# Two image blocks in a row (linear attention, then a selective scan): a written-out program, its side work placed by tables, and the scan in skewed halves

### Which function is being tuned?

```python
x = x + L0(_gn(x))      # group norm of 4 channels, then block 0
x = x + L1(_gn(x))      # group norm, then block 1
# L0: q, k, v, o = four 128x128 products of x; q, k = elu + 1; a softmax over the points
#     weighs k; q and k are rotated by sin/cos; kv = k^T v by head; res = q kv / (q . mean k)
#     lepe = depthwise 5x5 convolution of v;  out = w_proj (res + lepe) * o
# L1: layer norm, the 128 channels as 4 sequences of 32; each: xz = x W_in, causal convolution
#     of 4 taps, silu; dt, B, C = products of it; delta = softplus(dt W_dt + b)
    def step(h, inp):
        u_t, d_t, B_t, C_t = inp
        h = jnp.exp(d_t[:, :, None] * A) * h + (d_t * u_t)[:, :, None] * B_t[:, None, :]
        y = jnp.einsum('nds,ns->nd', h, C_t)
        return (h, y)
# y * silu(z), W_out, skip, layer norm, a 128x128 product
```

### Which lines change?

The steps and their instructions stay, except where said here; their order changes on all engines. `periods`, its loop and the numbers in the chains go. `program` writes all eight batches out, and a table per engine gives each step of each chain of each batch its place: below 100 ahead of the first unit, then 100 + 4 * unit + side. SP's order is one list.

```diff
-
-            work = [chain(b, j), 0, None if places is None else iter(places)]
+            next(work[0], None)
+            work[1] = next(work[2], IDLE)
+        def begin(chain, b, places):
+            work = [chain(b, b % 2), 0, iter(places)]
+        def program(chains, places, unit, finish):
+
+            works = [begin(chain, b, steps) for chain in chains for b, steps in places[chain.__name__].items()]
+            segment(works, START - 1)
+                    seg = iter(range(START + SIDES * (GROUPS * b + g), START + SIDES * (GROUPS * b + g + 1)))
+                    unit(b, b % 2, g, lambda: segment(works, next(seg)))
             finish()
-            run([begin(back, B - 1, 1)], 0, SEGMENTS)
+            segment(works, IDLE - 2)
...
-        LAG = 1
-        LEAD = 2
```

```diff
+            def loads(b, j):
+                for k in range(SG):
+                    for which, (copies, sem) in enumerate(((Bs[k], "b_copied"), (Cs[k], "c_copied"))):
+                        if (b, k, which) == (0, 0, 0):
+                            continue
+                        yield
+                        sp.wait_ge(S("bc_out"), 16 * (b + 1))
+                        if b > 0:
+                            sp.wait_ge(S(("b_ready", "hc_ready")[which]), GROUPS * (b - 1) + SG + k + 1)
+                        rows = bc_dram[j, which, SG * k:SG * k + SG]
+                        sp.dma_start(copies[:], rows.unsqueeze(0).broadcast_to([DD, SG, 4 * T])).then_inc(
+                            S(f"{sem}_{k}"), 16)
+                sp.wait_ge(S("delta_out"), 16 * 2 * (b + 1))
+                wait(sp, "decay_ready", GROUPS * (b - 2) + SG * (kg + 1))
...
+                "loads": {
+                    0: (3, 4, 4.5, 5.5, 6, 7, 8.5,),
+                    1: (12, 13, 13.5, 14, 14.5, 15.5, 16, 17,),
...
                 "tail": {
-                    1: (102.938, 110.562, 123,),
```

```diff
             def front(b, j):
-                yield 0
+
+                if b == 0:
+                    yield
+                    pe.wait_ge(S("xg0_ready"), b + 1)
+                    project(F1[:, T:2 * T], 2).then_inc(S("v_done"), 1)
+                yield
                 pe.wait_ge(S("xg0_ready"), b + 1)
                 wait(pe, "kvm_ready", b)
                 for i in range(2):
-                    last = mm(F0[:, T * i:T * i + T], wt("wqkvo", C * i, C), xg0[:], start=True, stop=True)
+                    last = project(F0[:, T * i:T * i + T], i)
                 last.then_inc(S("qk_done"), 1)
-                yield 8
-                pe.wait_ge(S("q_ready"), b + 1)
+                yield
+                if b == 0:
+                    project(BIN[:, 0, 0:T], 3).then_inc(S("o_done"), 1)
+                else:
+                    pe.wait_ge(S("q_ready"), b + 1)
+                    pe.wait_ge(S("k_ready"), b + 1)
+                    project(F0[:, 0:T], 2)
+                    project(F0[:, T:2 * T], 3).then_inc(S("o_done"), 1)
+
+                yield
+                pe.wait_ge(S("mq_ready"), b + 1)
                 pe.wait_ge(S("k_ready"), b + 1)
-                for i in range(2):
-                    last = mm(F0[:, T * i:T * i + T], wt("wqkvo", C * (2 + i), C), xg0[:], start=True, stop=True)
-                last.then_inc(S("vo_done"), 1)
-
-                yield 14
-                pe.wait_ge(S("mq_ready"), b + 1)
-                pe.wait_ge(S("o_ready"), b + 1)
+                if b > 0:
+                    pe.wait_ge(S("o_ready"), b + 1)
                 mm(F0[:, 0:T], Mq[:], kraw[:], start=True, stop=True).then_inc(S("eff_done"), 1)
...
-                    yield (22, 25, 25, 26, 27, 28, 28, 29)[n]
+                    if n % 2 == 0:
+                        yield
...
-                yield 28
-                pe.wait_ge(S("zs_ready"), b + 1)
+                yield
+                pe.wait_ge(S("bc_ready"), b + 1)
+                for half in range(2):
+                    rows = slice(2 * DS * half, 2 * DS * half + 2 * DS)
+                    last = mm(BIN[:, half, :], wt("pickb")[rows], bc[rows, :], start=True, stop=True)
+                last.then_inc(S("b0_done"), 1)
+                yield
+                pe.wait_ge(S("z_copied"), 1)
+                pe.wait_ge(S("rl_ready"), 1)
                 pe.wait_ge(S("delta_ready"), b + 1)
                 for half, bank in enumerate((Y, F2)):
                     last = mm(bank[:], wt("pick")[DI * half:DI * half + DD], delta[DI * half:DI * half + DD, :],
                               start=True, stop=True)
                 last.then_inc(S("delta_bc"), 1)
+            def feed(b, j):
+
+                for kg in range(2):
+                    for half in range(2):
+                        yield
+                        pe.wait_ge(S("du_ready"), b + 1)
+                        wait(pe, ("b_half", "b_ready")[half], GROUPS * b + SG * kg)
+                        if b == 0 and kg == 0:
+                            pe.wait_ge(S("xs_ready"), 1)
+                        p0 = DI * half + DD * kg
+                        mm(DU[:, half, :], wt("pick")[p0:p0 + DD], du[j][p0:p0 + DD, :], start=True,
+                           stop=True).then_inc(S(f"du_bc_{half}"), 1)
...
+                    pe.wait_ge(S("hc_ready"), u + 1)
+                if u == 0:
                     pe.wait_ge(S("decay_ready"), SG)
                 last.then_inc(S("y_summed"), 1)
-
-            def start():
-                broadcast_du(0, 0, 0)
-
-            def unit(b, j, g, side, more):
-
-                side()
-                if g == SG - 1:
-                    broadcast_du(b, j, 1)
-                elif g == GROUPS - 1 and more:
-                    broadcast_du(b + 1, 1 - j, 0)
                 side()
                 side()
-                if g >= LAG:
-                    collect(b, j, g - LAG)
-                elif not isinstance(b, int) or b > 0:
-                    collect(b - 1, 1 - j, GROUPS + g - LAG)
-                side()
...
+                "feed": {
+                    0: (20, 22.5, 30, 102,),
+                    1: (118.1, 118.4, 130.07, 134.2,),
...
+                    1: (28.5, 29.5, 30.5, 102.2,),
```

```diff
+                if b == 0:
+                    yield
+                    pad(b, F1[:, T:2 * T])
...
+                if b == 1:
+                    act.wait_ge(S("z_copied"), 1)
+                    af(flat(zs[0][:]), flat(zs[0][:]), ACT.Silu).then_inc(S("zs_ready"), 1)
                 act.wait_ge(S("xp_done"), b + 1)
-                wait(act, "y2_ready", b - 1)
-                af(flat(zs[j][:]), F2[:], ACT.Silu).then_inc(S("zs_ready"), 1)
+                af(flat(zs[b % 3][:]), F2[:], ACT.Silu).then_inc(S("zs_ready"), 1)
...
+                yield
+                act.wait_ge(S("z_done"), 1)
+                nc.scalar.copy(flat(zs[0][:]), Y[:]).then_inc(S("z_copied"), 1)
+                yield
+                act.wait_ge(S("b0_done"), 1)
+                for half in range(2):
+                    nc.scalar.copy(halves(Bs[0], half), BIN[:, half, :]).then_inc(S("b0_ready"), 1)
+                yield
+                multiply_skip(b, j)
...
+            def unit(b, j, g, side):
+                side()
+                side()
+                decay(b, j, g)
+                side()
+                side()
```

```diff
+            def bin_half(b, g, half):
+
                 u = GROUPS * b + g
-                first = GROUPS * (B - HALVED)
...
+                dve.wait_ge(S(f"du_bc_{half}"), 2 * b + g // SG + 1)
+                if u == 0:
+                    dve.wait_ge(S("b0_ready"), half + 1)
+                elif g < SG:
+                    dve.wait_ge(S(f"b_copied_{g}"), 16 * (b + (g > 0)))
+                wait(dve, ("h_half", "h_ready")[half], u)
+                v.tensor_tensor(BIN[:, half, :], DU[:, half, :], halves(Bs[g % SG], half), ALU.mult).then_inc(
+                    S(("b_half", "b_ready")[half]), 1)
+
+            def scan_half(u, half):
+
+                dve.wait_ge(S(("b_half", "b_ready")[half]), u + 1)
+                dve.wait_ge(S("decay_ready"), u + 1)
+                wait(dve, "y_summed", u - 3)
+                v.tensor_tensor_scan(halves(hst[u % 4], half), flat(dec[u % 4][:, 2 * half:2 * half + 2, :]),
+                                     BIN[:, half, :], 0.0, ALU.mult, ALU.add).then_inc(
+                                         S(("h_half", "h_ready")[half]), 1)
+
+            def unit(b, j, g, side):
+                u = GROUPS * b + g
+                bin_half(b, g, 0)
...
+                if u > 0:
+                    scan_half(u - 1, 1)
...
+                scan_half(u, 0)
                 side()
+                bin_half(b, g, 1)
                 side()
+
+            def finish():
+                u = GROUPS * B - 1
+                scan_half(u, 1)
+                dve.wait_ge(S("h_ready"), u + 1)
+                part = halves(hst[u % 4], 1)
+                v.tensor_tensor(part, part, halves(Cs[u % SG], 1), ALU.mult).then_inc(S("hc_last"), 1)
...
+                "front": {
```

(7 more changed lines are left out.)

719 lines of the change are left out of this document (361 added, 358 removed), and 37 rows, old and new, of the table places.

### Where does the old version spend its time?

One profiled execution on the slowest core, in us unless ns is written; L12 is line 12 of the kernel. 1 busy time (PEld: TensorE's weight loads), 2 busy tenths in 40 slices (PEclk: granted clock), 3 DMA queues, 4 the chain that ended last, 5 costly groups with the idle time before them and its releaser, 6 DMA issues.

```text
span 364.0 us, 5551 instructions
## 1 busy us (share of the span) xinstructions
PE 273.2 (75%) x1882; PEld 130.7 (36%) x1882; DVE 272.0 (75%) x334; ACT 218.2 (60%) x408; POOL 201.7 (55%) x135
## 2 busy tenths in 40 slices
PE   1596894899594866987998669878966776965763
PEld 1264552344232333533453235325522211421321
DVE  1632156999212599787999897979999988999992
ACT  2334777563843798359775985697667637552211
POOL 0030302576250279827875797377758666876760
PEclk9999898569788799898799999988999756585598
DMA  7230409730159907782689177908881792197000
GB/s 254 97 90 14 104 16 339 287 88 24 45 127 273 354 34 192 248 306 80 161 292 333 38 206 251 338 27 236 252 307 43 255 309 102 54 331 251 0 14 14
DMA packets 27075, 61.73 MB, mean 170 GB/s; under 512 B 2992, under 2 KB 14896, under 8 KB 27056
## 3 DMA queue, kind: packets, MB, share of 16 engines
q1 hardware_dynamic: 26768, 60.88, 52.6%
q10 hardware_dynamic: 288, 0.61, 0.5%
HBM read 54.62 MB, written 6.86 MB: 169 GB/s over the span
## 4 chain that ended last, share of the span: by engine, by line
PE 30%; DVE 20%; DMA 16%; POOL 9%; issue 9%; ACT 9%; SPq 6%; POOLq 0%; DVEq 0%; ACTq 0%
DVE hst L1190 7%; PE F L430 6%; POOL hst L958 6%; DMA V<-v_scratch 6%; PE DB L554 3%; DVE DB L1165 3%; DMA bc_scratch<-bc 3%; PE Y L581 3%; DVE hst L1177 3%; DVE DB L1161 3%; DMA Cs<-bc_scratch 2%; SPq L253 2%; PE F L408 2%; DVE hst L1180 2%; SPq L229 2%
## 5 line engine op out<-in xcount | busy, mean ns | idle before, releaser
L958 POOL TENSOR_TENSOR hst<-hst,Cs 128x1024 f32<-128x1024 f32 x48 | 113.3, 2361 | 87.9 <-DVE hst L1190 87.9
L1190 DVE TENSOR_TENSOR_SCAN hst<-dec,DB 128x1024 f32<-128x1024 f32 x48 | 109.6, 2283 | 4.4 <-ACT dec L841 3.4
L841 ACT ACTIVATE dec<-dlt,negA 128x1020 f32<-128x1020 f32 x60 | 67.6, 1142 | 17.8 <-DVE hst L1180 9.8
L1165 DVE TENSOR_TENSOR DB<-DB,Bs 128x1024 f32<-128x1024 f32 x48 | 59.0, 1228 | 10.9 <-PE DB L554 5.7
L581 PE MATMUL Y<-hst,CCs 128*32 128x256 f32 x512 | 52.0, 453 | 10.8 <-POOL hst L955 7.0
L955 POOL TENSOR_TENSOR hst<-hst,Cs 128x512 f32<-128x512 f32 x31 | 38.7, 1269 | 15.8 <-DVE hst L1177 15.7
L430 PE MATMUL F<-V,wpatch 128*32 128x256 f32 x512 | 34.8, 395 | 5.0 <-DMA V<-v_scratch 5.0
L581 PEld LDWEIGHTS Y<-hst,CCs 128*32 128x32 f32 x512 | 15.0, 120 | 48.1 <-issue 25.7
L554 PE MATMUL DB<-du,CCs 32*128 32x512 f32 x64 | 24.7, 855 | 4.7 <-DVE DB L1161 4.0
L909 POOL TENSOR_TENSOR tq<-QK,W0s 128x512 f32<-128x512 f32 x8 | 9.0, 1124 | 34.4 <-DVE QK L1071 34.4
L430 PEld LDWEIGHTS F<-V,wpatch 128*32 128x32 f32 x512 | 14.8, 110 | 20.5 <-DMA V<-v_scratch 6.7
(11 more groups left out here) (175 smaller groups left out, 507.9 us busy)
## 6 DMA issues: line engine op xcount, KB each, us to landing
Bs<-bc_scratch SPq DMA_DIRECT2D x32, 512.0 KB, 6.0
Cs<-bc_scratch SPq DMA_DIRECT2D x32, 512.0 KB, 6.9
dlt<-delta_scratch SPq DMA_DIRECT2D x15, 512.0 KB, 5.9
V<-v_scratch SPq DMA_DIRECT2D x32, 200.0 KB, 3.9
XN<-xn_scratch SPq DMA_DIRECT2D x28, 128.0 KB, 3.4
delta_scratch<-delta SPq DMA_DIRECT2D x16, 128.0 KB, 4.2
v_scratch<-vpad SPq DMA_DIRECT2D x8, 211.5 KB, 2.1
bc_scratch<-bc SPq DMA_DIRECT2D x8, 128.0 KB
```

The lines of the kernel that those rows point to most:

```text
L841: af(dec[g % 4][:, :, 1:T], dlt[2 * j + g // SG][:, :, 1:T], ACT.Exp, scale=negA[:, g:g + 1]).then_inc(S("decay_ready"), 1)
L958: tt(hst[g % 4][:], hst[g % 4][:], Cs[g % SG][:], ALU.mult).then_inc(S("hc_ready"), 1)
L1165: v.tensor_tensor(flat(BIN), flat(DU), Bs[g % SG][:], ALU.mult).then_inc(S("b_ready"), 1)
L1190: v.tensor_tensor_scan(hst[g % 4][:], flat(dec[g % 4][:]), flat(BIN), 0.0, ALU.mult, ALU.add).then_inc(S("h_ready"), 1)
```

### What were the times without the change?

| | us |
|---|---|
| median of 3 runs | 365.04 |
| lowest, highest | 363.38, 365.83 |
| span of the profiled execution | 364.0 |
| DVE busy in it | 272.0 (75%) |
| PE, ACT, POOL busy | 273.2, 218.2, 201.7 |

### What happened to the run time?

The kernel now needs 4.5% less time.

| | time, us (median, lowest to highest) | runs |
|---|---|---|
| before | 365.44 (363.38 to 367.67) | 4 |
| changed | 349.97 (345.39 to 354.01) | 4 |

The ratio is 0.955 (95% interval 0.943 to 0.967). A repetition on another chip gave 0.966 (0.956 to 0.977), 353.57 us. The forecast was 336.6 us with a range of 324 to 352: the sign was right, the time some 13 us too low, and the repetition's median lies 1.6 us above the range. The first profile (span 352.2) is of the longest of its four runs; beside it I read one of the repetition (span 347.3).

The account below looks back on a forecast made before the run. DVE was taken as the bound except before the first unit and in the passage to batch 1. Gains 18.3 + 2.0 + 6.6 + 0.4 + 1.5 - 0.4 = 28.4 us gave span 335.6, time 336.6, range 324 to 352.

Parts of the forecast that it names:

- Start of batch 0: Ahead of the first unit: u3 1.8 us earlier, du at 50.1, first multiply at 57.5; worth 0.5 by itself.
- Batch 1's data: Chain to batch 1's first unit: XN ends at 67.6, conv 75.8, cor 84, first multiply 99 us, not 112.84.
- A wait is added, and costs nothing: Batch 0's units 4 and 5 wait for sums on PE, its scan ends near 98, not 90; no cost.
- Second unit of batch 1: Passage to batch 1: second unit 7 us after the first, at 106, not 124.27; gain 18.3, ends 14 and 22.
- Halves and skew: DVE's units in skewed halves: pitch 3.42, not 3.59 us; 0.17 off each of 48 units, 1.36 a middle batch.
- The rival that halves cost: DVE's units: each half pays its own fixed time, 7.2 us more over 48 units, time 352; chance 0.05.
- Batches 1 to 6: Middle batches: 0.85 us of remaining idle time goes; with pitch 2.2 a batch, 6.6 for batches 2 to 4.
- The other batches: Gains of 2.0 us in batch 1's seven remaining units, 0.4 in batch 5, 1.5 in batch 6; batch 7 loses 0.4.
- DVE's queue is full: Rival: waits all but vanish in batches 1 to 4, 6 and the passage, 13 us in all: 324; chance 0.12.
- The waits only move: Rival: batch 1's chain meets batch 0's crowded start on ACT and DMA, no gain in the passage: 355; chance 0.10.
- PE sums too late: Rival: PE's sums queue behind 14 waits for DU's buffer, DVE stands 3.5 us at each, 49 in all: 385; chance 0.05.
- My conditions for being wrong: Cor after 90, a middle batch over 34.5 us, or DVE's waits on y_summed going on behind batch 1.

Follow-up runs that it names:

- experiment 9: Changed kernel with batch 0's first B tile loaded through DRAM again, without the two products and two ACT copies that made it: 0.972 of the kernel before.
- experiment 6: Changed kernel with 8 additional unused products on PE ahead of four convs that wait for XN4: 0.960 of the kernel before.
- experiment 10: Changed kernel with batch 1's conv, z, delta, and B and C products on PE moved behind batch 0's first four sums: 0.979 of the kernel before.
- experiment 7: Changed kernel without the loads of B and C in batches 1 to 7, output not the reference's: 0.924 of the kernel before.
- 12: Changed kernel with B and C in bfloat16, halving the bytes of their loads, with order and waits kept: 336.08 us, 0.924 of the kernel before.
- experiments 2 and 3: Changed kernel with whole units on DVE in batches 0 to 5, 1.070 of the kernel before; and with halves in the old unskewed order, 1.029.
- 4: Changed kernel with the first B and C loads of batches 2, 3, 4, 6 and 7 issued earlier on SP: 1.017 of the kernel before.
- 8: Changed kernel with only the first B tile of batches 2, 3 and 6 issued earlier on SP: 0.956 of the kernel before.
- 11: Changed kernel with the C loads of batches 1 to 7 issued from ACT's queue, not SP's: 364.92 us beside 363.64 for the kernel before.
- 5: Changed kernel with batch 5's DU broadcasts on PE ahead of batch 7's first two lepe steps: 0.962 of the kernel before.

### Why was the prediction right in sign and 13 us too low?

- *Start of batch 0*: forecast 57.5, measured 57.7 and 57.0; du ends within 1 us of its date, XN of batch 1 0.8 and 1.5 us ahead of its own. Right, with some luck: u3 was taken to come 1.8 earlier and came 1.7 earlier, but the terms written for it add up to 1.3. The first B tile's price of 0.5 at the start was right too; its worth in all is about 4 (experiment 9), since SP's place and the bytes that it saves were not in the sum.
- *Batch 1's data*: conv at 75.7 and 74.7 (75.8), cor at 84.2 in the second profile (84), 88.0 in the first. The 8 us that I took for conv to cor hold where PE keeps its clock (8.1 in experiment 6); they are 9.5 in the second profile and 12.3 in the first, where products take 2.07 and not 1.1.
- *A wait is added, and costs nothing*: right, as far as experiment 10 shows it. DVE is idle for 11 to 14.5 us in batch 0, forecast some 10. Only 0.4 to 2.2 of it stood at the fifth and sixth scan; most of it stood at nmx and DU, which hang behind the same products on PE.
- *Second unit of batch 1*: 18.3 forecast, 15.1 and 19.8 measured. Right, within the ends 14 and 22, but two terms made up for each other: cor to the first multiply took 16.1 and 16.0 us and not 14.9, the first unit to the second 4.9 and 4.3 and not 7. The 7 was the middle of two ends, and no row had it.
- *Halves and skew*: the pitch is 3.43 as forecast (3.42). The rival that halves cost is refuted: the durations of a unit went from 3.52 to 3.78 us, and DVE's busy time stayed at 272 to 273. By the rule of the Trainium skill, VectorE: DVE Perf Modes, section "The TRN2 errata", small tiles pay a fixed time each; the trace agrees for the durations and not for the pitch, where another instruction stands between. But the 0.17 a unit did not come either. By the sum 0.86 a batch of it (1.36 less 0.5 of gaps) would have left DVE's busy time; that is 95.9 us in batches 2 to 4 before and 96.3 now. The 3.59 and 3.42 were read between bare units, and most units have another chain's step among them, which filled the gap before. Two multiplies in a row with one xl between them, before and then in the first profile, are 3.88 and 3.81 apart, a gain of 0.07:

```profile
213.69 1.23 DVE L1165 TENSOR_TENSOR DB<-DB,Bs 128x1024 f32<-128x1024 f32 x1
...
217.57 1.23 DVE L1165 TENSOR_TENSOR DB<-DB,Bs 128x1024 f32<-128x1024 f32 x1
```
```profile
233.05 0.69 DVE L1233 TENSOR_TENSOR DB<-DB,Bs 128x512 f32<-128x512 f32 x1
...
236.86 0.69 DVE L1233 TENSOR_TENSOR DB<-DB,Bs 128x512 f32<-128x512 f32 x1
```

- *Batches 1 to 6*: **the step that failed.** "I let 0.85 of the rest go", and with the pitch 2.2 a batch for batches 2 to 4. Measured: 0.3 a batch in the first profile, 0 in the second. The waits that I let go did go (for cor 0.95 a batch before, one of 0.24 now). In their place came B tiles (7.7 us from batch 2's on), which no row of before had shown there, and longer waits for DU and a sum, behind transfers such as V and XN4. I had treated the loads as hidden. Without their traffic (experiment 7) or with half of it (12) the 2.2 a batch are there, and all of them are idle time: DVE is busy for 95.9 and 96.0 us of 99.7 and 99.2. So the sum was right for a kernel whose loads are hidden, by a larger fall of the idle time and a smaller gain of the halves than it says.
- *Why the loads no longer hide*: not because the batches are shorter, for batches 2 to 4 are as long as before and their DMA share is the same (0.63 to 0.67, 0.66 to 0.68 before). The traffic comes in a denser burst and later. In the 12 us around the start of batch 2 the share is 1.00 at 366 GB/s and was 0.76 at 265; around the starts of batches 3 and 4 it is 0.93 and 0.90 and was 0.89 and 0.82. The first B load of batches 2 to 7 leaves SP 4 to 10 us ahead of the first multiply that needs it, 8 to 12 before.
- *The other batches*: the 2.0 of batch 1 came in the second profile (30.0 us from its second unit to batch 2, 32.1 before) and not in the first (32.5), where DVE waits 2.4 for the product that ga reads. Batch 5 was to win 0.4 and lost 0.6 to 1.1, the 1.5 of batch 6 did not come (32.3 and 34.5 us, 32.3 before), and batch 7 lost 2.4 to 2.8 us and not 0.4: DVE has 1.7 us more to do there, and waits 1.8 for B in the first profile or 1.4 for DU in the second.
- *Rivals*: "DVE's queue is full" (324) did not occur, not even without these transfers: experiments 7 and 12 come to 338 and 336, which is the forecast itself. "The waits only move" was right in its mechanism and wrong in its place: I put it into the passage and it happened behind it. "PE sums too late" didn't occur as told; but by experiments 2 and 3 its neighbour, DU too late, was as near as one place in DVE's order.
- My conditions for being wrong had two hits: a middle batch over 34.5 us (up to 37.2), and waits for sums behind batch 1 (one, of 2.4).

Open: whether another order of the same loads gets the 13 us back. Three others were tried (4, 8, 11) and none did. That the burst and the later issue are why B is waited for now and wasn't before is argued from the rows; no run restores the old spacing of the loads in the changed kernel.

### What carries over to other kernels?

When a change is to close the idle time of the bounding engine, don't take the transfers that were hidden before as hidden still. Read their share around the batch start and not over the batch: it was 0.65 by stretch and 1.00 there. Here a wait in an in-order queue could be moved but not removed: the reorderings of experiments 4, 5, 8 and 11 put it in another place or on another engine and won 1% at most, and halving the bytes removed nearly all of it. A pitch read between bare instructions is not the pitch of a queue in which other steps already fill the gaps. Skewing the halves was worth more as slack for the producer of a shared operand than as pitch.

### What was unexpected of the hardware?

A load of 256 KB to Bs landed in 4.8 us where one of 512 KB took 7.3, in a kernel in which all loads of B and C were halved and the rest was the same. POOL's multiplication of 1024 columns took 2136 ns with a bfloat16 factor from SBUF and 2365 with a float32 one; DVE's with 512 columns did not change (687 ns, 689 in the second profile). The halves of a unit cost 0.26 us more by their durations, and DVE's busy time did not rise by that.
